# Clears between GpSimd's transfers in place of pacing by tiles, and other gates for its scatters

**Trace summary.** How to read it: one execution, slowest core, us unless ns; L and a number is a source line. 1 busy time by engine, 2 the same in 40 slices (tenths; PEclk the granted TensorE clock), 3 DMA queues, 4 the chain that set the end, 5 groups by cost and what they waited for, 6 DMA issues and landing times.

```text
span 484.6 us, 11571 instructions
## 1 busy us (share of the span) xinstructions
PE 420.7 (87%) x3193; PEld 364.2 (75%) x3215; DVE 390.0 (80%) x1805; ACT 318.9 (66%) x860; POOL 331.4 (68%) x336
## 2 busy tenths in 40 slices
PE   6889999999989999989988899999999999993000
PEld 5467877787767877758678799999999999993000
DVE  4546799999999999998788677779979788797556
ACT  3689988889878888878746466655656665561000
POOL 2411258887867878766586768777777777777773
PEclk9999999999999999999999899999999999997555
DMA  8635764764743547328300456567767776745222
GB/s 248 215 122 197 238 225 158 246 209 153 234 166 117 206 155 233 124 54 268 89 30 33 127 141 169 157 156 192 190 184 186 196 202 187 192 129 162 71 76 70
DMA packets 82275, 78.84 MB, mean 163 GB/s; under 512 B 7795, under 2 KB 67619, under 8 KB 80934
## 3 DMA queue, kind: packets, MB, share of 16 engines
q1 hardware_dynamic: 73446, 60.99, 42.1%
q0 software_dynamic: 8192, 16.86, 12.1%
q10 hardware_dynamic: 576, 0.26, 0.2%
HBM read 44.44 MB, written 33.65 MB: 161 GB/s over the span
## 4 chain that ended last, share of the span: by engine, by line
DVE 40%; PE 39%; issue 9%; POOL 6%; ACT 3%; DMA 1%; DVEq 1%; ACTq 0%; POOLq 0%; SPq 0%
PE bank L1038 15%; PE bank L1023 13%; POOL yy L640 6%; DVE bn L1099 5%; DVE prob L1115 4%; DVE no_edge L1093 3%; PE bank L1010 3%; DVE row_out L1157 3%; DVE z L1128 2%; DVE x_sb L1140 2%; DVE mv L1104 2%; DVE top_no L1269 2%; DVE x_sb L1136 2%; PE bank L1036 2%; DVE top L1264 1%
## 5 line engine op out<-in xcount | busy, mean ns | idle before, releaser
L587 POOL DMA_INDIRECT expert_bins<-row_out,slots x128 | 141.3, 1104 | 39.6 <-issue 32.5
L640 POOL DMA_INDIRECT yy<-expert_results,slots x128 | 136.4, 1066 | 39.0 <-issue 32.3
L789 ACT ACTIVATE hidT<-bank,b_cols 128x128 f32<-128x128 f32 x316 | 86.5, 382 | 53.1 <-PE bank L1023 47.1
L1038 PE MATMUL bank<-w_sb,hidT 128*128 x632 | 93.9, 291 | 0.0
L1038 PEld LDWEIGHTS bank<-w_sb,hidT 128*128 128x128 f32 x632 | 84.6, 195 | 2.0
L1023 PE MATMUL bank<-xgT,w_cur 128*128 128x128 f32 x632 | 77.7, 276 | 0.0
L890 PEld LDWEIGHTS bank<-vh,probT 128*128 128x128 f32 x512 | 63.3, 192 | 15.5 <-issue 13.9
L1023 PEld LDWEIGHTS bank<-xgT,w_cur 128*128 128x128 f32 x632 | 73.8, 192 | 0.1
L882 PE MATMUL bank<-featT,qT 128*128 128x512 f32 x128 | 65.3, 592 | 1.8 <-issue 0.3
L890 PE MATMUL bank<-vh,probT 128*128 128x128 f32 x512 | 65.5, 276 | 1.1 <-ACT probT L672 1.1
L1386 DVE SCALAR_TENSOR_TENSOR y<-bank,xg 128x128 f32<-128x128 f32 x158 | 47.1, 343 | 23.4 <-PE bank L1038 22.5
(11 more groups left out here) (153 smaller groups left out, 755.3 us busy)
## 6 DMA issues: line engine op xcount, KB each, us to landing
adj_sb<-in_adj_dram SPq DMA_DIRECT2D x16, 1024.0 KB, 6.1
expert_bins<-xg SPq DMA_DIRECT2D x10, 1032.0 KB, 9.5
expert_results<-y SPq DMA_DIRECT2D x78, 128.0 KB
xg<-expert_bins SPq DMA_DIRECT2D x38, 258.0 KB, 4.1
x_sb<-in_x_dram SPq DMA_DIRECT2D x16, 256.0 KB, 8.6
out_dram<-x_sb SPq DMA_DIRECT2D x15, 256.0 KB
expert_bins<-row_out,slots POOLq DMA_INDIRECT x128
w_all<-in_L_ffn_w_dram SPq DMA_DIRECT2D x1, 2048.0 KB, 13.8
```

The lines of the kernel that those rows point to most:

```text
L587: nc.gpsimd.indirect_dma_start(bins[u], bass.IndirectOffsetOnAxis(ap=slots[:, g, i, j:j + 1], axis=0), row_out[:, r, j, i, :], None).then_ ...
L640: nc.gpsimd.indirect_dma_start(yy[:, b, i, j * D:(j + 1) * D], None, results[0:rows, :], bass.IndirectOffsetOnAxis(ap=slots[:, g, i, j:j + 1],
L789: r = nc.scalar.activation(hidT[:, t % NB, c * P:(c + 1) * P], hidden_of(t, c), ACT.Relu, bias=b1_cols[:, bass.ds(e * FC + c, 1)])
L1038: m2 = mm(out_psum(t), hidT[:, t % NB, c * P:(c + 1) * P], w2_sb[:, bass.ds((e * FC + c) * D, D)], start=False, stop=(c == FC - 1))
```

**Old kernel.**

- time, median of 3 runs: 488.38 us (484.26 to 490.92)
- the profiled execution: 486.35 us, its span 484.6 us
- PE, DVE, ACT, POOL busy: 420.7, 390.0, 318.9, 331.4 us
- 128 scatters on POOL: 141.3 us busy, mean 1104 ns
- 128 gathers on POOL: 136.4 us busy, mean 1066 ns
- weight copies on DVE (L1355): 158, mean 286 ns

**Task.**

```python
x = x + gnn(layernorm(x), adj, W, a_1, a_2, a_12, W_1, W_2)      # x: (16, 512, 128) f32, adj: (16, 512, 512)
x = x + ffn(layernorm(x), gate_w, gate_b, w1, b1, w2, b2, gamma, beta)

def gnn(feat, adj, ...):
    h = feat @ W
    e = leaky_relu((h @ a_1).T + h @ a_2 + (h @ a_12) @ h.T, 0.2)
    attention = softmax(where(adj > 0, e, -9e15))
    return elu(feat @ W_1 + (attention @ feat) @ W_2)

def ffn(x, ...):                                     # 16 experts, hidden 256, top 2
    top, no = top_k(x @ gate_w + gate_b, 2)
    expert_out = relu(x @ w1[e] + b1[e]) @ w2[e] + b2[e]       # for each expert e
    y = x + sum(softmax(top) * expert_out[no])
    return layernorm(y) * gamma + beta
```

**Modification.** A clear of 480 columns of bf16 on GpSimd (`pause`) follows the second transfer (`j == 1`) of each pair: of the scatters of graphs 12 to 15 (16 clears) and of the gathers of graphs 0 to 10 (44 clears). The rule of five tiles for four gathers goes; each gather now asks for one tile more than the one before it. In a turn, three scatters wait for the logits, sets and ranks of graph k-3 in place of scores and exponentials, and two of them now stand ahead of the second inverse deviation. The final sums of graph g move from tile 46 + 10 g to 48 + 12 g.

```diff
-    BURST = 4
+    PAUSE_BEHIND, PAUSE, PAUSED = (1,), 480, 11
...
+        idle_sb = sb("idle", [P, PAUSE], BF16)
...
-        STATS = {g: 46 + 10 * g for g in range(G - 2)}
+        STATS = {g: 48 + 12 * g for g in range(G - 2)}
...
-        def tiles_for_gather(g, n):
-
-            paced = last_tile(0) + 1 + (g * TPG * K + n) // BURST * (BURST + 1)
-            return min(max(last_tile(g) + 1, paced), NT)
...
+                if g >= G - 4:
+                    pause(j)
+
+            pauses = [0]
+
+            def pause(j):
+
+                if j in PAUSE_BEHIND:
+                    wait_for(pool, s_pause, pauses[0])
+                    nc.gpsimd.memset(idle_sb[:, :], 0.0).then_inc(s_pause, 1)
+                    pauses[0] += 1
...
-            def after_prob(k, n):
-                if has(k, 0):
-                    pool.wait_ge(s_exp, k * TPG + n)
+            def after_step(k, s):
+
+                if has(k, 0):
+                    pool.wait_ge(s, k - 2)
...
                     scatter_row(k - 4, 0, 1)
-                    after_prob(k, 1)
+                    after_masked(k, 1)
                     scatter_row(k - 4, 1, 0)
-                    after_masked(k, 1)
+                    after_step(k, s_logit)
                     scatter_row(k - 4, 1, 1)
                 if has(k, -2):
                     rstds(0, k + 3, s_mv1, s_rs1)
                 if has(k, 4):
                     scatter_row(k - 4, 2, 0)
+                    after_step(k, s_member)
+                    scatter_row(k - 4, 2, 1)
+                    after_step(k, s_rank)
+                    scatter_row(k - 4, 3, 0)
                 if has(k, 2) and k <= G:
                     rstds(TPG, k - 1, s_mv2, s_rs2)
                 if has(k, 4):
-                    after_masked(k, 2)
-                    scatter_row(k - 4, 2, 1)
                     after_masked(k, 3)
-                    scatter_row(k - 4, 3, 0)
-                    after_prob(k, 3)
                     scatter_row(k - 4, 3, 1)
...
                     for j in range(K):
-                        pool.wait_ge(s_y, tiles_for_gather(g, i * K + j))
+                        pool.wait_ge(s_y, min(last_tile(g) + 1 + i * K + j, NT))
...
+                        if g < PAUSED:
+                            pause(j)
```

More of the change, by code:

```diff
@@ L217, in graph_attention_and_routed_experts @@
         s_place = sem("places_made")
+        s_pause = sem("pauses_over")
         s_gap, s_gtanh = sem("gap_made"), sem("gate_tanh_made")
```

**Forecast.** The prediction took GpSimd's 128 back-to-back gathers to set the end. Gather clears 22 us, later first gather 5 us, less 2.5 us back, made 24.5 us on 488.4: 512 us, range 499 to 520.

**Effect.** Slower: a run takes 1.9% more time than it did.

The changed kernel took 497.22 us (median of 10 runs, 495.10 to 500.22) against 487.89 us for the kernel before: ratio 1.0191, 95% interval 1.0158 to 1.0225, so 9.3 us slower. The forecast was 512 us, range 499 to 520; a change of 1.9% lies just within 2%, to which the forecast gave a chance of 0.07. The profiled execution took 499.16 us, its span 497.4 us.

A forecast was written before the change was run, and what follows sets the result against it.

The forecast's parts named there:

- What bounds the kernel: Gather stage: GpSimd issues 128 gathers back to back and sets the end; TensorE ends near 440 us, 28 gathers run alone.
- the price of a gather clear: Gathers of groups 0 to 10: 44 clears of 480 columns at about 0.50 us each add 22 us.
- The gaps: Around each added clear: gaps taken as no cheaper than the bare 0.30 us gap it replaces.
- a possibility on the other side: Gathers: clears fall where gathers were stretched anyway, costing 0.1 us each; with shorter scatter turns, about 486 us.
- The forecast's own give-back: Gathers pushed behind 440 us, where nothing stretches them: some 20 times 0.12 us, 2.5 us back.
- The scatter clears: Scatters of groups 12 to 15: 16 clears, 8 us, waits take 3, so the first gather starts 5 us later.
- The gates and the tile rule: Graph stage gates counted as nothing, 3 us doubt either way; removing the gather pacing gives nothing.
- The possibility that the gates shorten every turn by 0.5 us: Graph stage: new scatter gates take GpSimd out of VectorE's way, shortening each of 16 turns by 0.5 us.
- The later final sums: End of the kernel: the later slots have room between gathers; no time was added for them.

**Why the direction was right and the size wrong.**

**What bounds the kernel.** The forecast said that GpSimd issues 128 gathers back to back and sets the end, and that TensorE's end does not matter. That held. TensorE's busy time is unchanged (420.7 and 420.8 us), and the last gather moved from 476.58 to 489.38 us together with the end, which stays 8.0 us behind it. One row was misread, at no cost to the sum: 98 gathers and not 100 lie ahead of the one at 439.81 us, so up to there a gather took 1.40 us on average and not 1.374, and behind it another 29 follow, at 1.27 us each.

**The main cause.** The clears of 480 columns behind 44 gathers make the kernel slower. With those clears left out and all else of the change kept, it took 486.07 us instead of 497.22 (ratio to the kernel before 0.9957 instead of 1.0191): they cost 11.15 us, more than the whole net loss of 9.3 us. With clears of 8 columns in the same 60 places it took 485.42 us, what it took with no clears at all (485.19 us), so it is the length of the clear and not the added instruction.

**The step that failed most: the price of a gather clear.** The forecast took 0.50 us for each, 22 us, and gave back 2.5 us for gathers that fall behind TensorE's end. The measured net is 11.15 us, 0.25 us each. Two things were missed or taken too small.

- The gaps. The forecast took those around a clear as no cheaper than the bare gap of 0.30 us. A clear starts at once behind the transfer, and the transfer behind it starts after 0.16 us. A clear of 0.52 us thus adds 0.38 us, 17 us for 44. From start to start it is the same: 1.62 us with a clear between two gathers, 1.25 us without. The clear of 8 columns shows it too: 0.12 us of clear plus 0.19 us of gap are what the bare gap was.
- What is given back while VectorE copies weights. A gather that meets a copy is stretched, to 1.4 or 1.6 us. A clear that meets a copy holds the copy up instead: beside the same kernel without gather clears, the copies' busy time rises from 37.2 to 43.9 us and the gathers' falls from 134.2 to 129.8 us. VectorE has room for that: TensorE's last matmul ends at 441.0 us without the gather clears and at 441.2 us with them. Only 13 of the 44 clears overlap a copy in the trace; the other 31 have none beside them. The other way round, clears behind the last 32 gathers, all after the last copy, cost 11.2 us for 31, 0.36 us each, and left the gathers' busy time at 136.4 us, no less than the 135.0 us without clears. The forecast had this sharing only as a possibility on the other side, in which clears fall into time where gathers were stretched anyway and cost 0.1 us each; the measured 0.25 us lies between that and the 0.50 us of the sum.

The forecast's own give-back, 20 more gathers behind TensorE's end at 0.12 us each, was too large: 99 gathers start ahead of that end without the gather clears and 90 with them, so 9 move, about 1.2 us at the 0.13 us between 1.40 and 1.27 (an estimate). That is part of the 4.4 us by which the gathers' busy time fell, and the rest is put down to clears that stand beside copies in the place of gathers.

The medians and the traces differ some: the stretch from the first to the last gather grew by 13.1 us between the two profiled executions, the medians by 11.15 us. In the traces the 44 clears take 23.9 us (0.54 us each, as some are held up themselves), less 6.2 us of gaps and 4.4 us of stretching: 13.3 us.

**The scatter clears.** The forecast had the 16 clears behind scatters start the gathers 5 us later. That was too much. The first gather starts 1.9 us later than in the kernel before, and 0.7 us later than in the changed kernel without any clears (304.29 and 303.63 us); leaving the 16 out beside the 44 gained 0.9 us (486.07 to 485.19 us), within the intervals. The first four lie ahead of a wait of GpSimd for VectorE's statistics, which lasts 2.82 us with clears and 4.84 us without, and swallows them. From the end of that wait to the first gather it is 39.5 us with clears and 37.0 without: 2.5 us for the other twelve. The wait ahead of the last group's scatters, 1.53 us before and 2.01 us in the changed kernel without clears, is gone with them, so it takes part of the cost, as forecast. That VectorE's statistics came 1.9 us earlier in the trace with clears (264.75 against 266.64 us) hides the rest; why they did is open.

**The gates and the tile rule.** The forecast put both at nothing. Alone on the kernel before, the gates took 489.88 us (ratio 1.0023, interval 0.9995 to 1.0051) and the removed rule 488.77 us (0.9992, interval 0.9965 to 1.0018). Both were right within the intervals. The possibility that the gates shorten every turn by 0.5 us, 8 us in all, falls with this.

**The later final sums: missed.** The forecast only noted that they have room at the end. Moved alone from tile 46 + 10 g to 48 + 12 g they make the kernel faster: 485.23 us, ratio 0.9921 (0.9892 to 0.9950). That is 3.4 us under the 488.58 us of the kernel before beside it, and it hides part of what the clears cost: 11.15 for the gather clears, 0.9 for the scatter clears, less about 3 for the sums is 9. Why the place of the sums matters is open. Across the profiled executions, one of each kernel, without long gather clears and with sums at the old place, the gathers are busy for 136.4 to 140.2 us; with the later place, in four kernels, for 134.2 to 136.1 us. The time from the first gather to the last goes with it, 174.2 to 178.0 us against 172.0 to 173.9 us. A fifth kernel with later sums, the one with the late clears, had 136.4 us of busy time; up to its 97th gather, where those clears begin, it took 134.4 us, against 134.8 to 138.5 us at the old place and 133.0 to 134.6 us in the other four. That points to VectorE's copies falling beside gathers less often, but this is an argument and not shown.

**The sum.** Forecast 22 + 5 - 2.5 = 24.5 us; measured 11.15 + 0.9 - 3 = 9 us. The gather clears and the scatter clears were priced at about twice to five times what they cost, and the later sums, taken as nothing, gave 3 us back. All three point the same way, and so the time fell below the range. The give-back of 2.5 us, of which about 1.2 us came, errs the other way, by too little to matter.

**What to carry to other kernels.**

On a GpSimd that issues transfers back to back, price an added instruction by the gap it replaces and not only by its own time: a clear of 0.12 us was free here, and of one of 0.52 us all beyond the gap was paid when no weight copy ran beside it. When GpSimd and VectorE's copies get in each other's way, ask which of the two has room: a clear that makes the copy wait moves the loss to the engine with slack. But count how often they meet: here 13 times in 44. A schedule constant that rides along with a change deserves a run of its own; here one number was worth 3.4 us beside a net loss of 9.3, with the other sign.

**What the runs showed of the hardware that was not expected.**

- A GpSimd clear directly behind an indirect DMA starts with no gap, and the next indirect DMA 0.16 to 0.19 us behind the clear, against 0.30 us between two indirect DMAs. The Trainium skill, page "Perfetto Trace Analysis", section "GPSIMD Engine Instruction", warns that spans of GpSimd instructions are unreliable and that start-to-start spacing should be used. Here both ways agree: 1.25 us from start to start with and without a clear of 8 columns, and 1.62 us with one of 480.
- A VectorE weight copy of 128x256 f32 has a median of 283 ns in both kernels, but its longest was 519 ns before and 815 ns with the clears: the sharing shows as a wait of single instructions, not as a slower rate for all.
- The clear itself took 0.52 us for 480 columns where the line through the clears of 128 and 2048 columns gave 0.50, and with weight copies beside it up to 1.38 us.
